# One context load of a pipelined cross-attention loop issued ahead of a group of on-chip copies instead of behind it

### What is the reference?

```python
def _L0_xattn_ref(tgt, memory, mask, Wq, bq, Wk, bk, Wv, bv, Wo, bo):
    q = heads(tgt @ Wq + bq) / jnp.sqrt(jnp.asarray(D_K, tgt.dtype))
    k = heads(memory @ Wk + bk)
    v = heads(memory @ Wv + bv)
    scores = jnp.einsum('bhqd,bhkd->bhqk', q, k)
    scores = jnp.where(mask[:, None, :, :], NEG_INF, scores)
    attn = jax.nn.softmax(scores, axis=-1)
    ctx = jnp.einsum('bhqk,bhkd->bhqd', attn, v)
    ctx = ctx.transpose(0, 2, 1, 3).reshape(b, -1, HIDDEN)
    return ctx @ Wo + bo
...
x = x + _L0_xattn_ref(_layernorm(x, axis=-1), ctx_1024, mask_BxSxS2_bf0, ...)   # x (8, 64, 256), ctx_1024 (8, 1601, 256)
```

### Which lines change?

In the loop over the batches, the load of part 1 of the context of the batch next but one is issued after the load of the first half of the queries and before the wait for the first four key slices and their stackings; before, it followed these stackings. Nothing else is changed. In the last round of the loop the same call loads two late weights in place of the context.

```diff
--- before.py
+++ after.py
@@ -520,9 +520,9 @@
                 load_context(sp, b + 2, 0)
                 sp.wait_ge(scores_ready, b * G + G // 2)
                 load_q(b + 1, 0)
+                load_context(sp, b + 2, 1)
                 ring.wait_taken(sp, [USE["K", b + 1, n] for n in range(NCH)])
                 stack_keys(sp, 0, stacked)
-                load_context(sp, b + 2, 1)
                 sp.wait_ge(scores_ready, b * G + G)
                 load_q(b + 1, 1)
                 ring.wait_taken(sp, [USE["K", b + 1, NCH + n] for n in range(NCH)])
```

### Where does the old version spend its time?

How to read it: one execution, slowest core, us unless ns; L and a number is a source line. 1 busy time by engine, 2 the same in 40 slices (tenths; PEclk the granted TensorE clock), 3 DMA queues, 4 the chain that set the end, 5 groups by cost and what they waited for, 6 DMA issues and landing times.

```text
span 437.3 us, 10944 instructions
## 1 busy us (share of the span) xinstructions
PE 409.6 (94%) x4338; PEld 378.1 (86%) x4338; DVE 321.9 (74%) x571; ACT 299.2 (68%) x550; POOL 128.4 (29%) x243
## 2 busy tenths in 40 slices
PE   8889798999999899999999999999999999988876
PEld 7688698999899789999999999989999998966655
DVE  5576657778777768787778778777877588757884
ACT  2746878677857686778577857785778467864532
POOL 4060343343333242433333315424252021111000
PEclk9999999999999999999999999999999999999998
DMA  7768989994799679977996799689958980000001
GB/s 236 211 138 191 246 249 225 227 219 124 172 224 245 170 166 231 236 191 165 233 246 182 178 234 237 180 185 230 249 159 193 208 200 1 1 3 1 2 8 41
DMA packets 41890, 74.76 MB, mean 171 GB/s; under 512 B 8296, under 2 KB 31984, under 8 KB 41840
## 3 DMA queue, kind: packets, MB, share of 16 engines
q1 hardware_dynamic: 34656, 61.20, 58.2%
q0 software_dynamic: 7184, 12.87, 11.5%
HBM read 21.57 MB, written 2.62 MB: 55 GB/s over the span
## 4 chain that ended last, share of the span: by engine, by line
PE 64%; DMA 10%; ACT 8%; DVE 8%; SPq 7%; issue 3%; DVEq 0%; ACTq 0%
PE ring L1067 22%; PE ring L1055 13%; PE ring L1282 10%; PE score_banks L1129 8%; DMA k_stack<-keysT 7%; SPq L424 5%; PE ring L1085 4%; ACT probs L678 4%; PE ring L1060 3%; PE score_banks L1060 2%; DMA context<-in_ctx_dram 2%; DVE keysT L932 2%; ACT keysT L672 2%; ACT probsT L656 1%; DVE probs L943 1%
## 5 line engine op out<-in xcount | busy, mean ns | idle before, releaser
L617 POOL DMA_DIRECT2D probsT<-spare x192 | 93.9, 497 | 162.7 <-DVE spare L1006 145.1
L656 ACT ACTIVATE probsT<-ring 128x256 f32<-128x256 f32 (+1 forms) x209 | 99.8, 518 | 47.1 <-PE ring L1055 44.3
L678 ACT ACTIVATE probs<-probs,xmin 128x1608 f32<-128x1608 f32 x64 | 105.1, 1642 | 28.4 <-DVE xmin L943 28.4
L943 DVE CUSTOM_DVE_ANT_0 probs<-score_banks,mask_add 128x1608 f32<-128x1608 f32 x64 | 117.0, 1829 | 8.0 <-PE score_banks L1129 7.3
L1055 PE MATMUL ring<-cst,probs 128*128 128x128 f32 x686 | 93.5, 275 | 6.0 <-DVE ctxT_lo L925 2.4
L1055 PEld LDWEIGHTS ring<-cst,probs 128*128 128x128 f32 x686 | 75.7, 140 | 11.6 <-issue 3.2
L932 DVE SCALAR_TENSOR_TENSOR keysT<-ring,cols,keysT 128x402 fp32r<-128x402 f32 x64 | 39.4, 634 | 45.8 <-ACT keysT L672 45.4
L1129 PE MATMUL score_banks<-k_stack,q_stack 96*128 96x512 f32 (+1 forms) x256 | 61.3, 361 | 5.7 <-DMA k_stack<-keysT 5.6
L1067 PE MATMUL ring<-wv_hi,ctxT_hi 128*128 128x256 f32 x208 | 62.0, 298 | 0.5 <-DVE ctxT_lo L925 0.5
L1067 PE MATMUL ring<-wv_lo,ctxT_hi 128*128 128x256 f32 x208 | 58.8, 283 | 0.0
L1067 PE MATMUL ring<-wv_hi,ctxT_lo 128*128 128x256 f32 x208 | 58.7, 282 | 0.0
(11 more groups left out here) (178 smaller groups left out, 526.2 us busy)
## 6 DMA issues: line engine op xcount, KB each, us to landing
k_stack<-keysT SPq DMA_DIRECT2D x192, 201.0 KB, 4.4
context<-in_ctx_dram SPq DMA_DIRECT2D x14, 768.0 KB, 6.5
probsT<-spare POOLq DMA_DIRECT2D x192, 52.0 KB, 3.3
q_stack<-q_pairs SPq DMA_DIRECT2D x45, 64.0 KB, 4.4
mask_b<-in_mask_BxSxS_bf_dram SPq DMA_DIRECT2D x16, 100.1 KB, 3.7
context<-in_ctx_dram SPq DMA_DIRECT2D x3, 512.0 KB, 7.5
q_pairs<-late POOLq DMA_DIRECT2D x2, 448.0 KB, 6.3
q_pairs<-spare POOLq DMA_DIRECT2D x2, 448.0 KB, 7.3
```

The lines of the kernel that those rows point to most:

```text
L617: pool.dma_start(moved_T(g % 4)[s * BLK:(s + 1) * BLK, r], blocks[r * BLK:(r + 1) * BLK, s * KPAD // NB:(s + 1) * KPAD // NB])\
L656: return nc.scalar.activation(dst, src, ACT.Copy)
L678: nc.scalar.activation(probs[:, g % 2, 0:KS], probs[:, g % 2, 0:KS], ACT.Exp, bias=xmin[:, g % 2:g % 2 + 1], scale=-1.0, accum_out=psums[: ...
L943: nc.vector.tensor_tensor_reduce(out=probs[:, g % 2, 0:KS], in0=scores_flat[:, 0:KS], in1=mask_add[:, :], scale=1.0, scalar=3.0e38, op0=AL ...
```

### How long did it take before?

| | |
|---|---|
| median of 3 | 437.53 us (437.46 to 438.16) |
| profiled execution | 439.13 us, span 437.3 us, granted TensorE clock 0.996 |
| TensorE busy (weight loads) | 409.6 us, 94% (378.1 us, 86%) |
| VectorE, ScalarE busy | 321.9 us, 74%; 299.2 us, 68% |
| DMA, mean | 171 GB/s |
| second context part, one load | 768 KB and a tail of 65 KB |
| one stacking | 201 KB, median 4.4 us from issue to landing |

### What happened to the run time?

New time over old: 1.010, so slower.

| | median us | range, runs | ratio to before, 95% interval |
|---|---|---|---|
| before | 437.50 | 436.36 to 438.24, 6 | |
| after | 442.67 | 440.31 to 444.62, 6 | 1.010 [1.0064, 1.0135] |

The change makes the kernel slower by 1.0%. Forecast were 438.0 us and a range up to 440.8. The profiled execution after the change took 442.41 us with a span of 440.6 us, 3.3 us more than before; TensorE's busy time grew only from 409.6 to 411.8 us. Its waits (total, times, longest) say where time went: one wait for a stacked key has become 4.5 us long.

A forecast was written before the change was run, and what follows sets the result against it. The prediction took TensorE to bound the steady batches; seven batches times about 0.1 us gave +0.7 us (at worst +4, at best -1.4), so 438.0 us, between 436.3 and 440.8.

The forecast's parts named there:

- TensorE bounds the kernel, and only the wait for a stacked key is within reach: Steady batches: TensorE busy 9.60 of 10.00 us; reachable waits for stacked keys 5.6 us over the run, 0.4 here.
- The load goes into an idle stretch of the DMA engines and is through as the stackings start; TensorE pays about 0.1 us a round: Steady batch: 833 KB load out at about 236 us, takes 7 to 8 us, DMA 46% busy; about 0.1 us each.
- the round that was read: The steady batch whose profile, about 233 to 256 us, the prediction used, with 0.4 us of wait for a stacked key.
- Seven rounds times the figure of one: Sum over the batch loop: seven batches times about 0.1 us, +0.7 us on the likeliest course.
- The free stretch of 10 us: Steady batch, 233.3 to 243.4 us: SyncE issues nothing, and the 2.0 us of load issue was to go there.
- The worst case: First three stacking transfers in each of seven batches land 0.6 us later, +4 us in all.
- The second stackings start some 2 us earlier, which earns nothing: Second group of stackings in a steady batch: starts some 2 us earlier, but no TensorE wait stands on it.
- the forecast's way to a faster kernel: Stackings and loads behind them stop crowding; nine waits of 5.6 us mostly go, giving 434.5 us; chance of faster 0.22.

### Why was the prediction wrong?

**The main cause.** The kernel went from 437.50 to 442.67 us. TensorE's score products need keys that SyncE copies into place by transfers on chip, the stackings. In the first round of the loop over the batches the moved load, 833 KB of context, now goes out just before the first stackings, beside the 768 KB of the other context part. Their keys land 10.2 us after issue, where they landed within 5.0; TensorE waits 4.5 us for them where it waited for nothing, and goes on at a lower clock. The products after the ones that waited start 5.42 us late. With the new order in the first round alone the kernel took 443.27 us (median of ten; ratio 1.0076 [1.0035, 1.0118] from six of them); with it in all other rounds and the old order in the first, 437.89 us (1.0015 [0.9973, 1.0057]).

**"TensorE bounds the kernel, and only the wait for a stacked key is within reach": right.** That wait is where the time went: its total rose from 5.6 to 8.2 us, by a single wait of 4.5 us.

**"The load goes into an idle stretch of the DMA engines and is through as the stackings start; TensorE pays about 0.1 us a round": right for the round that was read.** There the load was issued 7.5 us before the stackings, these landed after 2.8 to 4.7 us as before (2.9 to 4.7), and TensorE was busy 9.63 of 10 us in the window with them, against 9.60. The run that kept the new order in all rounds but the first bears it out.

**"Seven rounds times the figure of one": this step failed.** The first round is not like the others. SyncE comes to it late, held by the first batch's stackings and the stores of the queries, and issues mask, context part, queries and stackings nearly without a pause from 59 us on, with the DMA engines at 100% from 64 us. The free stretch of 10 us, on which the sum rests, is 1.6 us there (63.47 to 65.02 us in SyncE's timeline before the change). And the slack was small already: in one execution with the old order in that round TensorE waited 3.6 us. The sum should have had a term of its own for the first round: 4.60 us of later start and 0.82 us more until the next score products, 5.42 us in the pair of traces. The worst case, 0.6 us in each of seven rounds, capped the delay at a size taken from a round with room. The range wasn't even that wide: 437.5 us and 4 us more is 441.5 us, while it ended at 440.8; the measured 442.67 us lie above both.

**"The second stackings start some 2 us earlier, which earns nothing": borne out.** In the round that was read they start 1.1 us earlier (259.90 us against 257.55, in a trace that runs 3.4 us behind). From 84 to 150 us the trace of before waits 2.0 us for stacked keys, that of after 0.4 us. But the trace with the old order in all rounds but the first waits 0.3 us there, and after 84 us 2.1 us in all, against 2.2 after the change and 4.0 before it. The difference belongs to the one execution of before, not to the order. The same answers the forecast's way to a faster kernel, in which the stackings no longer crowd and 434.5 us come out: with the new order from the second round on the time was 1.0015 of before.

**What in the load costs.** Not the number of transfers: with two still issued ahead, but only 193 KB in them, 437.66 us. Not SyncE's later start of the stackings, nor the load's place in SyncE's queue: issued from GpSimd's queue at about the same time, with the stackings starting as early against TensorE's work as before the change, 442.55 us. What is left is the bytes that move at the same time. The Trainium skill, "DMA: Bandwidth & Descriptors", section "Issuing engines are not separate DMA queues", says that transfers from all issuing engines run on the same 16 DMA engines and interleave. This case's runs agree, with a wait of 4.3 us from GpSimd's queue against 4.5 us from SyncE's.

**How firm the rest is.** The context bytes issued ahead of the first stackings in the first round, and the medians: none, 436.80 us; 768 KB (old order in that round), 437.89; 833 KB (part 1 instead of part 0), 437.70; 961 KB, 437.66; 1601 KB, 442.67. Up to 961 KB the medians lie within 1.1 us, and then they jump. Behind the jump stands the share of executions at 441 us or more: none of eight with nothing ahead, five of 58 with part 0 ahead, two of ten with part 1, none of ten with 961 KB, 18 of 20 with both parts (from either queue). The traces have the landing of the stackings: at most 4.4 us with nothing ahead; 5.0 in one execution and 10.2 in another with part 0; 11.1 with part 1; 7.8 with 961 KB; 8.8 to 12.0 with both. So the bytes ahead don't fix the landing of a single execution: it looks like a race, which one part ahead mostly wins and two parts mostly lose. What decides it was not tried. Nor was it tried to load these parts earlier than the point at which SyncE is held.

### What carries over to other kernels?

A figure read in a steady round holds for the steady rounds; multiply it by the rounds like it, and read the first and the last round for themselves, above all when the issuing engine comes to the first one with a backlog. For a load that is put ahead of a transfer with a consumer, ask how many bytes are then in flight ahead of it and whether the DMA engines are idle in just that stretch: the same load was free with 7.5 us of room and cost 5.4 us in one place without it. Another queue gave no room here; fewer bytes ahead did. And a single trace can show the rarer case: time several executions before a wait in one of them is put down to the change.

### What did the runs show of the hardware?

- A TensorE wait of 4.5 us was followed by a lower clock: granted 0.84 in the window of 4 us that contains its end, 0.68 in the 2 us after it (78 to 80 us), a mix of the two levels of 1.2 and 2.4 GHz. Thirteen transposes took 2.98 us there, eleven took 1.42 us at the full clock. In the kernel without the wait the clock stayed at 1.00. From score product to score product the stretch took 5.00 us instead of 4.18 (the latter with 0.6 us of waits in it). Waits of 3.3, 3.6, 4.0 and 4.3 us in four other traces were followed by 0.50, 0.68, 0.50 and 0.64 from 76 to 80 us; after one of 1.1 us it was 1.00.
- With the DMA engines 99 to 100% busy from 64 to 66 us in both traces, stackings of 201 KB landed after 3.7 to 5.0 us before the change and after up to 10.2 us with both context parts (1.6 MB) ahead. So a busy share near 100% didn't tell how long a transfer took to land. With one part (0.8 MB) ahead the latest landed after 5.0, 10.2 or 11.1 us. The median over the run of before is 4.4 us.
- With one part ahead, the times of single executions on one core spread from 435.7 to 442.2 us (part 0, the kernel before) and from 436.5 to 443.0 us (part 1). The two that were traced at 441 us or more had a wait of 3.6 and 4.0 us for the first stackings of the first round; that the others at that level had it too is likely but not shown.
